# Order of turns put together from two schedules, and first-tile scores as 64-query products, in a two-layer kernel

## Chip, cores and metric

One core of a Trainium2 chip. The metric is the device time of one execution in microseconds; the kernel is run several times and the median stands for it.

## What is computed

Two layers, each a product of two branches that is added to the stream. Layer 0 has gated slot attention (two linear recurrences over 256 steps, here done in chunks of 8) times the silu of a mixture of 16 experts and a shared one. Layer 1 has a linear-attention encoder of 4 layers times the silu of a local-attention network of 2 layers:

```python
x = L0_attn_x                       # (8, 256, 128): batches, tokens, width
xn = _layernorm(x)
s = _L0_attn_ref(xn, ...)           # gated slot attention
g = _silu(_L0_ffn_ref(xn, ...))     # 16 experts, 8 chosen, one shared
x = x + s * g
xn = _layernorm(x)
s = _L1_attn_ref(xn, ...)           # encoder, 4 layers
g = _silu(_L1_ffn_ref(xn, ...))     # local attention, windows of 64, 2 layers
x = x + s * g
```

The scores of local attention, which the change touches, are

```python
bk = look_around(bk)                                 # a window's keys and those of the one before
sim = jnp.einsum('bhwid,bhwjd->bhwij', bq, bk)       # 64 queries against 128 keys
mask = (i < j) | (i > j + WINDOW) | (j == -1)
sim = jnp.where(mask, -finfo.max, sim)
attn = softmax(sim)
```

## The kernel before

All 8 batches of 256 tokens go through both layers. The tokens of a batch are two tiles (`t` = 0, 1) of 128.

Each engine has a set of generators, one for each stream of work: in layer 0 `g` (slot attention), `r` (its read-out, one batch behind) and `m` (the experts); in layer 1 `a` and `b` (two encoder pipelines), `s` (scores of local attention), `x` (the rest of local attention and its feed-forward); and small ones, `n` (layer norm), `p` (norm of layer 1's input), `i` (layer 1's setup on GpSimd), `c`, `o`, `q`, `z`. A generator gives out its instructions up to its next `yield`; this is one turn. The strings in `TURNS` say, engine by engine, whose turn comes next. So the order of an engine's queue is a string written out by hand, and the engines meet only through semaphores. An instruction that waits holds up all that stands behind it in its engine's queue.

In layer 0 the turns of one batch that the change moves are these. TensorE, `r`: `near_v` (L550), `far0`, `far1` (L565: 32 trace records each; `far1` reuses the banks that `far0` filled), `read` (L579), `og_t` (L586), `attn` (L593). Slot attention, `g`: `mid0`, `mid1` (L429, needs the softplus of ScalarE, L684), `decay` (L435), `near` (L448), `spread0`, `spread1` (L459), eight state turns (L479), `state_t` (L492), and at the next batch's start `x_t` (L390) and `fg1` (L398). Experts, `m`: `in` (L606, L607) and `out` (L615). DVE, `r`: `near_w` (two turns, L956), `far` (L964: one for each of the four banks, empties it), its reduction (L968), the sum with the norm's square mean `og_ms` (L972 to L979), `og` (L982); `g`: `to_mid` (L885), `qk_near` (L896, empties the `near` banks), `q_spread` (L905), the scans (L919); `m`: `hid` (L1011, L1013). GpSimd, `m`: `y` (L829, L832), which adds up the experts' parts; `r`: `og_rms` (L817); `g`: `q_heads` (L805), `v_keep` (L811). ScalarE: `part` (L746), the experts' tanh (L737), `og_t` (L723).

The setup stream `i` on GpSimd starts with two turns. The first waits for the tables of layer 1 and converts the identity and the window mask to bf16 (`ident_b`, `window_b`, L1599, L1600), which TensorE needs only for layer 1's scores. The second waits for the encoder's weights and adds one to some of the encoder's biases (L1604, L1605). These loads are issued on SyncE (L228 to L232) after batch 1's `kv_chunks` copies (L354).

In layer 1's `scores`, TensorE computes for each of 16 turns (8 batches, 2 layers) the scores of tile 0 and of tile 1, 8 heads each in two PSUM banks. Heads lie in pairs on the two halves of the partitions, so a product has 64 rows. Tile 0 takes all 128 queries against keys 0 to 127 in one product (L1369, `q_t` is the stationary operand, 64x128); tile 1 takes 64 queries at a time (L1371, 64x64), since each half sees other keys. A float32 product is two records of the trace. A bf16 product of the identity with the mask (L1374) closes each bank.

## Time and profile before

| | us |
|---|---|
| median of 3 runs | 1210.05 |
| lowest, highest | 1206.33, 1212.98 |
| the profiled execution | 1206.74 |
| its span, first to last instruction | 1204.1 |
| mean granted share of TensorE's clock in it | 0.968 |

The profiled execution's time includes 2.6 us outside its span. Layer 0 fills the span up to about 500 us, layer 1 begins there and overlaps with its end. Times in the rows are microseconds from the span's start. A timeline row gives start, duration, engine, line, operation, tile written and tiles read, and the number of instructions merged; in brackets stands the time that the engine was idle before it and what ended that.

### The profile page before, as it was taken

What the parts mean: (1) busy time and instruction counts of PE and PEld (TensorE: products, weight loads), DVE (VectorE), ACT (ScalarE), POOL (GpSimd) and SP (SyncE); (2) the same over time, 40 slices, a digit from 0 to 9 for tenths busy, and PEclk for the clock granted to TensorE, in tenths of its full rate; (3) what the DMA queues carried; (4) which work ended last, traced back from release to release, by engine and by line L of the source; (5) the groups of instructions that cost most, each with busy time, mean ns of one, the idle gap of its engine ahead of it and who ended that gap; (6) DMA issues with size and microseconds to landing.
All of it is one profiled execution on the core that took longest, in us unless ns stands there. A gap on an engine that the chain in (4) does not pass through costs nothing.

```text
span 1204.1 us, 26796 instructions
## 1 busy us (share of the span) xinstructions
PE 1059.1 (88%) x10016; PEld 777.0 (65%) x10032; DVE 958.6 (80%) x2142; ACT 692.9 (58%) x1724; POOL 583.8 (48%) x542
## 2 busy tenths in 40 slices
PE   4987998989999999698899899889988989997987
PEld 3665776767776777466656666466665655764664
DVE  2767778888878887889987977698796888779885
ACT  4362647474747464465666566556766657556453
POOL 3033232333233332747855667367665568275542
PEclk8998999999999999889989999899999999999999
DMA  5021000010001000100500000000000000000001
GB/s 180 2 65 53 12 2 23 2 24 2 15 2 24 2 15 2 36 15 18 176 6 8 13 12 10 3 12 12 10 12 3 13 12 10 3 11 12 19 22 36
DMA packets 25566, 27.25 MB, mean 23 GB/s; under 512 B 8496, under 2 KB 20288, under 8 KB 25440
## 3 DMA queue, kind: packets, MB, share of 16 engines
q1 hardware_dynamic: 25008, 24.77, 7.3%
q8 instruction: 81, 1.33, 0.4%
q10 hardware_dynamic: 432, 0.79, 0.2%
q14 instruction: 45, 0.37, 0.1%
HBM read 16.11 MB, written 2.10 MB: 15 GB/s over the span
## 4 chain that ended last, share of the span: by engine, by line
PE 49%; DVE 26%; ACT 10%; issue 8%; POOL 3%; another core or an unknown queue 1%; DMA 1%; POOLq 0%; SPq 0%; DVEq 0%; ACTq 0%
PE bank L615 4%; PE bank L1342 4%; PE bank L1314 4%; PE bank L606 4%; PE bank L607 3%; PE bank L1306 3%; PE bank L479 3%; ACT sim L1530 3%; PE bank L565 2%; PE bank L1449 2%; DVE l_sq L1787 2%; DVE norm L1783 1%; DVE l_sq L1793 1%; PE bank L459 1%
## 5 line engine op out<-in xcount | busy, mean ns | idle before, releaser
L832 POOL TENSOR_TENSOR y<-y,part 128x256 f32<-128x256 f32 x128 | 97.5, 762 | 231.2 <-ACT part L746 229.2
L746 ACT ACTIVATE part<-bank,mix 128x128 f32<-128x128 f32 x272 | 85.2, 370 | 89.5 <-PE bank L615 80.9
L1640 POOL TENSOR_TENSOR l_turned<-l_qk,l_rot 128x256 f32<-128x256 f32 x128 | 117.0, 945 | 14.1 <-ACT l_qk L1508 14.1
L1648 POOL TENSOR_TENSOR sim<-sim,sim_rec 128x1024 f32<-128x1024 f32 x32 | 60.6, 1897 | 99.6 <-DVE sim_rec L1824 99.6
L1644 POOL TENSOR_TENSOR rnorm<-norm,half_pow 128x16 f32<-128x16 f32 x32 | 105.9, 3308 | 2.6 <-DVE norm L1784 1.2
L1342 PE MATMUL bank<-l_w,l_h 128*128 128x512 f32 x192 | 93.0, 612 | 5.4 <-ACT l_h L1502 4.2
L615 PE MATMUL bank<-w_down_t,hid 128*128 128x128 f32 x544 | 89.8, 290 | 6.4 <-DVE hid L1013 5.5
L615 PEld LDWEIGHTS bank<-w_down_t,hid 128*128 128x128 f32 x544 | 76.7, 195 | 25.5 <-issue 15.7
L737 ACT ACTIVATE tanh_g<-bank 128x256 f32<-128x256 f32 x136 | 53.0, 389 | 65.4 <-PE bank L607 55.3
L1530 ACT ACTIVATE sim<-sim 128x128 f32<-128x128 f32 x256 | 75.2, 296 | 22.0 <-DVE sim L1818 21.9
L606 PE MATMUL bank<-xn_t,w_in_t 128*128 128x256 f32 x272 | 86.8, 401 | 0.2 <-issue 0.2
L607 PE MATMUL bank<-xn_t,w_in_t 128*128 128x256 f32 x272 | 82.2, 384 | 0.0
L1623 POOL TENSOR_TENSOR e_rstd<-e_var,half_pow 128x4 f32<-128x4 f32 x32 | 39.1, 1222 | 78.1 <-DVE e_var L1169 77.9
L1011 DVE SCALAR_TENSOR_TENSOR hid<-tanh_g,bank 128x256 f32<-128x256 f32 x136 | 55.7, 410 | 17.4 <-ACT tanh_g L737 16.4
L1783 DVE TENSOR_REDUCE norm<-l_sq 128x16 f32<-128x1024 f32 x32 | 38.9, 1216 | 36.3 <-ACT l_sq L1512 36.3
L1306 PE MATMUL bank<-e_h,e_w 128*128 128x512 f32 x128 | 63.1, 607 | 2.8 <-ACT e_h L1487 2.4
L1173 DVE TENSOR_SCALAR e_n<-x_enc,e_mom,e_rstd 128x128 f32<-128x128 f32 x128 | 61.7, 542 | 3.9 <-POOL e_rstd L1623 3.8
L1013 DVE TENSOR_TENSOR hid<-hid,bank 128x256 f32<-128x256 f32 x136 | 57.2, 420 | 4.7
L1342 PEld LDWEIGHTS bank<-l_w,l_h 128*128 128x128 f32 x192 | 32.7, 192 | 39.8 <-issue 17.8
L607 PEld LDWEIGHTS bank<-xn_t,w_in_t 128*128 128x128 f32 x272 | 52.8, 194 | 7.5
L1524 ACT ACTIVATE l_q_t<-bank 128x512 f32<-128x512 f32 x32 | 19.1, 595 | 60.2 <-PE bank L1352 60.2
L1441 PE MATMUL bank<-l_s,l_wm 128*128 128x512 f32 (+1 forms) x96 | 48.5, 618 | 5.3 <-ACT l_o L1562 3.9
(262 smaller groups left out, 2943.2 us busy)
## 6 DMA issues: line engine op xcount, KB each, us to landing
l_v<-l_v SPq DMA_DIRECT2D x32, 128.0 KB, 2.3
e_w<-L_attn_w SPq DMA_DIRECT2D x4, 768.0 KB, 7.2
w_in_t<-L_ffn_w_in SPq DMA_DIRECT2D x4, 512.0 KB, 5.9
kv_chunks<-kv SPq DMA_DIRECT2D x128, 16.0 KB
l_wm<-L_ffn_w SPq DMA_DIRECT2D x2, 789.0 KB, 8.3
l_w<-L_ffn_w SPq DMA_DIRECT2D x2, 768.0 KB, 9.5
w_down_t<-L_ffn_w_down SPq DMA_DIRECT2D x4, 256.0 KB, 6.4
e_row<-L_attn_row SPq DMA_DIRECT2D x2, 512.0 KB, 5.6
```

The costliest lines, as they stand in the source:

```text
L606: pe.matmul(M.tile(job)[:, 0:T], w_in_t[:, e, 0, :], h, start=True, stop=True)
L607: M.is_filled(pe.matmul(M.tile(job)[:, T:2 * T], w_in_t[:, e, 1, :], h, start=True, stop=True), job)
L615: last = pe.matmul(M.tile(job)[:, t * D:(t + 1) * D], hid[:, n % 2, t * P:(t + 1) * P], w_down_t[:, e, :], start=True, stop=True)
L746: last = act.activation(part[:, n % 2, t, :], M.tile(job)[:, t * D:(t + 1) * D], ACT.Copy, scale=mix[:, p, t, e:e + 1])
L832: ins = pool.tensor_tensor(y[:, p], y[:, p], part[:, n % 2], ALU.add)
L1173: last = dve.tensor_scalar(dst[:, t, :], x[:, t, :], mom[:, t, 0:1], rstd[:, t:t + 1], ALU.subtract, ALU.mult)
L1306: bank.is_filled(pe.matmul(bank.tile(job)[:], w1[:, k * P:(k + 1) * P], e["h"][:], start=True, stop=True), job)
L1342: Lo.is_filled(pe.matmul(Lo.tile(job)[:], l_h[:, t * P:(t + 1) * P], l_w[lf][:, a * INNER:(a + 1) * INNER], start=True, stop=True), job)
L1530: last = act.activation(sim[:, t, h, :], sim[:, t, h, :], ACT.Exp, accum_out=sim_sum[:, t, h:h + 1])
L1640: last = pool.tensor_tensor(turned[:, t, hs, to], qk[:, t, hs, src], by, ALU.mult)
L1644: pool.tensor_tensor(rnorm[:, t, :], norm2[:, t, :], half_pow[:], ALU.pow).then_inc(SL["rnorm"], 1)
L1648: pool.tensor_tensor(sim[:, t], sim[:, t], sim_rec[:, t].unsqueeze(2).to_broadcast([P, FH, P]), ALU.mult).then_inc(SL["weights"], 1)
```

## The change

The first tile's scores are computed as the second's are: sixteen products of 64 queries on quarters of the array where there were eight of 128 queries. The strings of turns differ for four engines. In words: on GpSimd the first two turns of `i` move from within batch 0's experts (before `y` number 7 and before number 9) to behind the last one (number 16), and `og_rms` of batches 3 and 4 comes earlier; on TensorE `far1` of batch 1 comes two turns earlier, `far0` of batches 2 to 5 comes to stand between the experts' `in` and `out`, `far1` of batches 3 and 5 in front of `mid0`, `read` earlier in batches 3, 4 and 5 (in batch 4 directly behind `far1`), and `og_t` and `attn` of batch 3 earlier, away from the next batch's start; on DVE the matching steps of the read-out move with them, and `near_w` of batches 2 to 5 goes ahead of `hid` number 1; on ScalarE the copy `og_t` of batch 3 and the first tanh of batch 4. SyncE's order stays.

```diff
                     for j in range(NB):
-                        for i in range(2 if t else 1):
+                        for i in range(2):
+
+                            keys, at = slice(WIN * (i + 1) if t else 0, WIN * (i + 1) + P if t else P), slice(j * P, (j + 1) * P)
                             for a, job in enumerate(jobs):
-                                rows, at = slice(FDH * a, FDH * (a + 1)), slice(j * P, (j + 1) * P)
-                                if t == 0:
-                                    pe.matmul(Lo.tile(job)[:, at], q_t[rows, j, 0:P], k_t[rows, j, 0:P], start=(j == 0), stop=False)
-                                else:
-                                    pe.matmul(Lo.tile(job)[WIN * i:WIN * (i + 1), at], q_t[rows, j, P + WIN * i:P + WIN * (i + 1)],
-                                              k_t[rows, j, WIN * (i + 1):WIN * (i + 1) + P], start=(j == 0), stop=False)
+                                rows = slice(FDH * a, FDH * (a + 1))
+                                pe.matmul(Lo.tile(job)[WIN * i:WIN * (i + 1), at], q_t[rows, j, t * P + WIN * i:t * P + WIN * (i + 1)],
+                                          k_t[rows, j, keys], start=(j == 0), stop=False)
...
     "tensor": (
...
-        "gggrggmmmrmrgggmmgmrmgmmgmmgmgmmgmgmmmmgrgmmgmgmmgggggmgggmmmmmggggggrggmmmmrrgggmmgmrgmmmgmmgmgmmmgrgmmmgmgmm"
-        "mmgrgmmgggmgmgmmgggmmmmmggggggrggmmmmrgggmmgmrgmmgmmgmgmmmmgrgmmmmggmmgmgmmmgggmgmgmmgggmmmrmmgggrgggrggmmmmrr"
-        "gggmmgmrgmmmgmmgmgmmmgrgmmmgmgmmmmgrgmmgggmgmgmmgggmmmmmggggggrggmmmmrgggmmgmrgmmgmmgmgmmmmgrgmmmmggmmgmgmmmgg"
+        "gggrggmrmmmrgggmmgmrmgmmgmmgmgmmgmgmmmmgrgmmgmgmmgggggmgggmmmmmggggggrggmmrmmrgggmmgmrgmmmgmmgmgmmmgrgmmmgmgmm"
+        "mmgrgmmgggmgmgmmgggmmmmmggggggrggmmrmmrgggmmgmrgmmmgmmgmgmmmgrgmmmgmgmmmmgrgmmgggmgmgmmgggmmmmmggggggrggmmrmmr"
+        "rgggmmgmgmmgmmgmgmmmmgrgmmmgmgmmmmgrgmmgggmgmgmmgggmmmmmggggggrggmmrmmrgggmmgmrgmmmgmgmgmmmmggmmmmggmmgmgmmmgg"
...
     "gpsimd": (
-        "connggmmmmmmngmgimrmimmmmmmmmmmggmmrmmmmmmmmmmmmmggmnmmmrmmmmmmmmmmmmmggmpmmmmmmmmrmmmmmmmmggmmmmrmmmmmmmmmmmm"
+        "connggmmmmmmngmgmrmmmmmmmmmiimmggmmrmmmmmmmmmmmmmggmnmmmrmmmmmmmmmmmmmggmpmmmrmmmmmmmmmmmmmggmmrmmmmmmmmmmmmmm"
```

The lines of DVE and ScalarE are changed in the same way for the steps named above.

## Rows read from the trace of the kernel before

**Rows 1.** The page: its first line, TensorE's and others' busy time, the granted clock.

```profile
span 1204.1 us, 26796 instructions
PE 1059.1 (88%) x10016; PEld 777.0 (65%) x10032; DVE 958.6 (80%) x2142; ACT 692.9 (58%) x1724; POOL 583.8 (48%) x542
PEclk8998999999999999889989999899999999999999
```

**Rows 2.** The page's part 4: the chain that ended last, shares by engine.

```profile
PE 49%; DVE 26%; ACT 10%; issue 8%; POOL 3%; another core or an unknown queue 1%; DMA 1%; POOLq 0%; SPq 0%; DVEq 0%; ACTq 0%
```

**Rows 3.** That chain in order of time, 40 to 130 us: start, duration, what.

```profile
75.66 12.71 issue
```

**Rows 4.** Timeline of GpSimd (POOL), 60 to 110 us.

```profile
75.26 0.40 POOL L811 COPY v_keep<-kv 128x256 f32<-128x256 f32 x1
88.39 0.30 POOL L1599 CAST ident_b<-layer_tables 128x128 bf16<-128x128 f32 x1 [12.73 <-DMA lnf_b<-L_attn_lnf_b]
88.63 0.40 POOL L1600 CAST window_b<-layer_tables 128x256 bf16<-128x256 f32 x1
...
89.67 2.93 POOL L817 TENSOR_TENSOR og_rms<-og_ms,half_pow 128x16 f32<-128x16 f32 x1
...
93.49 1.42 POOL L1604 TENSOR_SCALAR e_row<-e_row 128x256 f32<-128x256 f32 x1 [0.19 <-DMA e_w<-L_attn_w]
94.88 0.22 POOL L1605 TENSOR_SCALAR bq<-e_col 128x2 f32<-128x2 f32 x1
```

**Rows 5.** Timeline of SyncE's DMA issues (SPq), 60 to 130 us.

```profile
71.18 11.60 SPq L354 DMA_DIRECT2D kv_chunks<-kv  x16
...
85.20 0.43 SPq L230 DMA_DIRECT2D e_w<-L_attn_w  x1
```

**Rows 6.** Timeline of DVE, 60 to 110 us.

```profile
81.50 0.18 DVE L979 TENSOR_SCALAR og_ms<-og_ms 128x16 f32<-128x16 f32 x1
...
92.64 0.94 DVE L982 TENSOR_TENSOR og<-og,og_rms 128x256 f32<-128x256 f32 x1 [9.64 <-POOL og_rms L817]
...
94.90 1.40 DVE L896 TENSOR_TENSOR qk_near<-bank,tables 128x256 f32<-128x256 f32 x4
```

**Rows 7.** Timeline of TensorE (PE), 60 to 110 us.

```profile
95.79 1.99 PE L459 MATMUL bank<-qk_t,tables 64*64 64x256 f32 x16 [8.70 <-DVE qk_near L896]
```

**Rows 8.** Windows: stretch, length, busy time by engine, granted clock, DMA share, GB/s.

```profile
95.80:100.30 4.50, 4.50 (x25) 3.20 (x26) 3.29 (x8) 1.01 (x3) 0.31 (x1) 0.50 0.01 4
```

**Rows 9.** Timeline of TensorE in batch 2's read-out, 195 to 209 us.

```profile
200.90 2.03 PE L565 MATMUL bank<-v_state,slot_q_t 64*64 64x128 f32 x32 [1.48 <-DVE far L964]
202.86 3.59 PE L429 MATMUL bank<-softplus,tables 128*128 128x512 f32 x4
```

**Rows 10.** Timelines of TensorE in the read-outs of batches 3, 4 and 5.

```profile
262.95 1.99 PE L429 MATMUL bank<-softplus,tables 128*128 128x512 f32 x4 [1.29 <-ACT softplus L684]
...
322.55 2.04 PE L565 MATMUL bank<-v_state,slot_q_t 64*64 64x128 f32 x32 [1.48 <-DVE far L964]
...
383.01 1.98 PE L429 MATMUL bank<-softplus,tables 128*128 128x512 f32 x4 [1.28 <-ACT softplus L684]
...
408.29 0.67 PE L479 MATMUL bank<-kv_chunks,to_mid 64*64 64x128 f32 x16 [0.87 <-DVE k_state L919]
```

**Rows 11.** Timeline of DVE in batch 4's read-out, 318 to 334 us.

```profile
324.70 0.69 DVE L964 TENSOR_TENSOR far<-bank,tables 128x512 f32<-128x512 f32 x1 [0.97 <-PE bank L565]
```

**Rows 12.** Timelines of TensorE at the starts of two batches (`fg1` behind `x_t`).

```profile
251.50 0.43 PE L398 MATMUL bank<-xn_t,w_fg 128*64 128x256 f32 x1 [0.74 <-ACT xn_t L649]
...
311.06 0.43 PE L398 MATMUL bank<-xn_t,w_fg 128*64 128x256 f32 x1 [0.30 <-ACT xn_t L649]
```

**Rows 13.** Timelines of TensorE around score blocks: tile 0, tile 1, tile 0.

```profile
558.20 1.16 PE L1369 MATMUL bank<-l_k_t,l_q_t 64*128 64x128 f32 x16
...
567.70 1.10 PE L1371 MATMUL bank<-l_k_t,l_q_t 64*64 64x128 f32 x32
...
602.84 2.08 PE L1369 MATMUL bank<-l_k_t,l_q_t 64*128 64x128 f32 x16 [0.83 <-ACT l_k_t L1524]
```

## What is predicted, and from what

> **What bounds the kernel now.** I read the page first, the chain of waits next, and last the timelines around each changed turn. The page [rows 1] shows TensorE busy for 88% of the span, DVE for 80%, ScalarE and GpSimd well below. The chain that ended last lies for 49% on TensorE and 26% on DVE [rows 2]. So the program is a long TensorE queue with holes, and an edit is worth what it takes from a hole, or from a TensorE operation. The clock digits [rows 1] show a second loss: after a hole the granted clock may fall to its lower level, 1.2 instead of 2.4 GHz, and the work behind it takes twice as long.
>
> The largest hole in the layer-0 part is at 87 to 96 us. On the chain it reads as 12.71 us of "issue", from 75.66 us on, ahead of GpSimd's work [rows 3]. GpSimd's own rows tell what it is [rows 4]: after `v_keep` its next turn is `i`, which converts `ident_b` and `window_b` for layer 1, and it waits 12.73 us there for table loads. These are not even issued before the sixteen `kv_chunks` DMAs, which hold the queue from 71.18 for 11.60 us [rows 5]. Behind the waiting turn stands `og_rms` of batch 0. Its operand `og_ms` was ready at 81.68, but the result came at 92.60. DVE stands still for it for 9.64 us with `to_mid` and `qk_near` queued behind [rows 6]; TensorE needs `qk_near`'s evacuation for its next bank and stands still for 8.70 us [rows 7]. In the 4.5 us after it the granted clock is 0.50 [rows 8].
>
> **The change part by part.**
>
> *GpSimd's setup turns.* `i` (masks) and `i` (bias of layer 1) move from the middle of batch 0's experts to behind `y` number 16. The wait goes: `og_rms` can start when `og_ms` is there, at 81.68, and takes 2.93, so it ends at 84.6 instead of 92.6, 8.0 us earlier. What is late next: ScalarE's and TensorE's own work ahead, which ended by 87.1, so TensorE's hole shrinks from 8.70 to about 0.7. Then the clock has no reason to fall, and 4.5 us of work at half rate is 2.25 us saved. Together 10.25 us; the bounds are 8.0 (the low stretch comes elsewhere) and 8.70 + 2.25 = 10.95. In their new place the two turns cost GpSimd 0.3 + 0.4 + 1.4 + 0.2 = 2.3 us [rows 4]. By then (about 104 us) the tables and `e_w`, issued at 85.20 and there by 93.49, have landed, so no wait is added. Queued behind them is only `y` 0 of the next batch, which waits for ScalarE's first `part` anyway: cost nothing. If that cover were gone it would be 2.3 us. The `kv_chunks` DMAs that TensorE's first state turn needs are all issued by 82.8 [rows 5], before the hole even began.
>
> *Read-out of batch 2.* TensorE ran `far0` and `far1` back to back, and `far1` waited 1.48 us until DVE had emptied `far0`'s banks. Behind this hole the clock fell, and the four `mid` products took 3.59 us [rows 9] against 1.98 or 1.99 for the same ones elsewhere [rows 10]. The change puts one expert's `out` and a later one's `in` between the two, and pulls `near_w` on DVE ahead of `hid` so that `far0` can start early. I count 1.48 + 1.6 = 3.1 us; lower bound 0, if DVE, which now has the same work in less time, is late by as much.
>
> *Batches 3 to 5.* In batch 3 TensorE waits 1.29 us for ScalarE's softplus ahead of `mid0`, in batch 5 1.28 us [rows 10]. `far1` (2.0 us) now stands in front of `mid0` and fills these: 1.29 and 1.28. In batch 5 the reduction of `far` comes forward too, and with it goes what delayed the scans; 0.87 us of TensorE waiting for `k_state` [rows 10] may go. I take half, 0.4. In batch 4 the hole of 1.48 us [rows 10] is spread as in batch 2, but `read` now follows `far1` directly and must wait for one evacuation of `far`, 0.69 us [rows 11], so 0.8 is left. Against it, `attn` of batch 3 leaves the batch boundary, where it covered a wait for `xn_t`: with it that wait was 0.30, without it 0.74 [rows 12], so 0.4 is lost. On GpSimd `og_rms` (2.93 us) of batches 3 and 4 moves ahead of some `y` additions; the queue behind it is `y`, which on this engine mostly waits for ScalarE, so nothing. ScalarE's moved `og_t` copy and `tanh`: nothing. Sum of the three batches: 1.3 + 0.8 - 0.4 + 1.7 = 3.4 us; bounds 0 and 1.29 + 1.48 + 1.28 + 0.87 = 4.9.
>
> *Scores of the first tile.* Eight products of 64x128 queries become sixteen of 64x64, in each of 16 turns; each product is two records of the trace. The second tile's block has exactly the new shape and count: 32 records in 1.10 us, against 1.16 for the 16 records of the old one, both at full clock [rows 13]. So 16 x 0.06 = 1.0 us of TensorE, about half of it on the path (TensorE's share of the chain): 0.5 us. The two halves of the array that run beside each other now stream 128 keys per product just as before, so there is no reason for more. Bounds: the dearest 32 records of quarters in this trace are those of `far`, 2.03 us [rows 9], which would add 0.87 x 16 = 14 us of TensorE, half of it, 7, on the path. I take the nearer row, same line form, same operands: 0.5 gained. The block at low clock took 2.08 [rows 13]; for the new shape no row shows it, and I take the same.
>
> Sum: 10.25 + 3.1 + 3.4 + 0.5 = 17.2 us. Against the profiled execution (1206.74, span 1204.1) this gives 1189.5. The profiled time lies 3.3 under the median of the three runs; the mean of all four is 1209.0, and 1209.0 - 17.2 = 1191.8, which I predict.
>
> The page "TensorEngine Tiling (Array Packing)" of the Trainium skill, in its table under Theoretical Speedup, promises up to a factor of two where a dimension is 64 or less, which the queries now are. The trace doesn't agree: 1.10 against 1.16. Its rule as a mechanism of this kernel is the third rival below.
>
> **The rivals.**
>
> 1. *The quarters take the clock down.* If each of the 16 new blocks were followed by one low stretch as long as that at the `mid` products (1.6 us lost), this would cost 26 us: 1191.8 + 26 = 1218, slower than before. It cancels the gain from the eleventh block on. Against it: sixteen blocks of this shape run already, and the one at 567.70 is at full rate with no low stretch behind it in sight. Chance 0.02.
> 2. *Another wait takes the place of GpSimd's.* DVE or ScalarE is behind by the same amount at 88 us, and only half of the 10.25 is gained, or batches 2 to 5 give nothing because DVE's moved steps arrive late. One of them: 1197 to 1199; both: 1203. For it: DVE is busy for 80%. Against it: in that hole DVE itself stands still for 9.64 us. Both together 0.05; one alone is inside the forecast.
> 3. *The quarters halve the first tile's block.* 16 x 0.58 = 9 us of TensorE, half on the path: 1187; all of it: 1182. Against it stands the 1.10 us row. Chance 0.06.
> 4. *The quarters cost as `far` does.* 7 to 14 us back: 1199 to 1206. Chance 0.04.
> 5. *The turns do nothing*, since the date of the end is set by something that doesn't move (a load, a store): 1209. Nothing of the chain shows it; 0.03.
> 6. *More than the sum*: the shifted program loses other low stretches as well, in layer 1 above all: under 1184. Chance 0.05.
>
> **How the numbers follow.** The forecast, 1184 to 1200, has 0.75; the predicted time is its middle value by the sum. The low end adds the upper bounds (10.95 + 3.1 + 4.9 + 1.0 = 20, so 1189) and five microseconds for low stretches that come and go with small shifts. The high end takes 8.0 for the first part, 1.5 for all read-outs, and nothing for scores: 1199.5; one more for the spread of runs (1206.3 to 1213.0). With rival 3 and half of 4 this holds 8 in 10: 1183.5 to 1201. A measurement here can tell about 0.5%, 6 us. Faster by more than that (below 1204): forecast, 2, 3, 6 and half of 4, 0.93; within: 0.05; slower: 0.02.
>
> **What would show it.** GpSimd without the 12.73 us wait, `og_rms` right behind `og_ms`; TensorE's hole at 87 us under 1 us and the clock full there; the converted masks at about 104 us without a wait. No hole over 0.5 us ahead of `far1` in batches 2 and 4 and of `mid0` in 3 and 5; a new one of up to 0.8 us ahead of `read` in batch 4. First-tile score blocks of 1.05 to 1.15 us. I am wrong if the hole at 87 us is still several microseconds long with another releaser, if the distance gained by 500 us (about 17) has shrunk at the end, or if the first-tile blocks take near 2 us at full clock.

## The result, and the profile after

| | before | after |
|---|---|---|
| median of the runs of the comparison, us | 1209.43 (8 runs) | 1198.94 (8 runs) |
| lowest, highest | 1200.84, 1212.98 | 1194.92, 1203.51 |
| profiled execution, its span | 1206.74, 1204.1 | 1194.92, 1192.3 |
| mean granted share of TensorE's clock | 0.968 | 0.976 |

The ratio is 0.993, 95% interval 0.9908 to 0.9952. The change gains 10.5 us between the medians and 8.5 by the ratio; 17.2 were forecast. The time lies inside the range, 7.1 us above the value predicted.

The page of the changed kernel: its first line, busy time and granted clock, the chain's shares.

```profile
span 1192.3 us, 27308 instructions
...
PE 1055.3 (89%) x10272; PEld 771.2 (65%) x10288; DVE 958.0 (80%) x2142; ACT 694.8 (58%) x1724; POOL 583.6 (49%) x542
...
PEclk8999999999999999799999999999999989999999
...
PE 51%; DVE 26%; ACT 9%; issue 7%; POOL 3%; another core or an unknown queue 1%; DMA 1%; POOLq 0%; SPq 0%; DVEq 0%; ACTq 0%
```

Against [rows 1, 2] the 256 records more are the quarters. The chain is the same mix. What changed is dates, so I set the start dates of the same turns side by side, in both traces. In layer 0 a **stage** is the stretch from one batch's `x_t` product (L390) to the next one's; the read-out of batch n lies in the stage that batch n + 1 begins.

| stage (read-out in it) | before, us | after, us | gain | forecast |
|---|---|---|---|---|
| start to batch 1's `x_t` | 64.5 | 61.1 | 3.5 | 0 |
| 0 (setup turns) | 67.04 | 57.73 | 9.3 | 10.25 |
| 1 | 56.57 | 56.56 | 0 | 0 |
| 2 | 62.23 | 60.16 | 2.1 | 3.1 |
| 3 | 59.57 | 59.34 | 0.2 | 1.3 |
| 4 | 60.50 | 60.97 | -0.5 | 0.4 |
| 5 | 60.24 | 59.09 | 1.15 | 1.7 |
| batch 7's `x_t` to the first score block of layer 1 | 82.17 | 82.32 | -0.15 | 0 |
| first score block of layer 1 to the end | 691.3 | 695.1 | -3.8 | 0.5 |

The first line is start-up, which the change doesn't touch. Without it layer 0 is 12.3 us shorter in stages 0 to 5. One execution of each kernel says less than it seems to here: there are eighteen traces, of before, of after and of each run below, and where the order of a stage is the same, its length is too, except for stretches of low clock. Stage 0 takes 67.0 to 68.0 us in the four traces with the wait on GpSimd and 57.7 in the fourteen without (59.1 in two of them). Stage 2 in the order of before takes 62.2 in this trace and 60.64 in two others, so 1.6 of the 2.1 us are the clock of this one execution.

**Setup turns.** GpSimd, timeline of the changed kernel, 60 to 112 us.

```profile
71.79 0.40 POOL L811 COPY v_keep<-kv 128x256 f32<-128x256 f32 x1
...
78.77 2.93 POOL L817 TENSOR_TENSOR og_rms<-og_ms,half_pow 128x16 f32<-128x16 f32 x1 [1.02 <-DVE og_ms L979]
...
101.94 0.29 POOL L1598 CAST ident_b<-layer_tables 128x128 bf16<-128x128 f32 x1
102.17 0.40 POOL L1599 CAST window_b<-layer_tables 128x256 bf16<-128x256 f32 x1
102.55 1.07 POOL L1603 TENSOR_SCALAR e_row<-e_row 128x256 f32<-128x256 f32 x1
```

The wait of 12.73 us [rows 4] is gone, `og_rms` runs behind `og_ms`, and the two setup turns run without a wait at 101.9. DVE and TensorE behind it, timelines of the same kernel:

```profile
81.73 0.94 DVE L982 TENSOR_TENSOR og<-og,og_rms 128x256 f32<-128x256 f32 x1 [2.18 <-POOL og_rms L817]
```

```profile
84.69 1.09 PE L459 MATMUL bank<-qk_t,tables 64*64 64x256 f32 x16 [1.04 <-DVE qk_near L896]
```

DVE's wait fell from 9.64 to 2.18 us, TensorE's from 8.70 to 1.04 [rows 6, 7], and `spread` takes 1.09 us instead of 1.99. The window that answers [rows 8] (stretch, length, busy time by engine, granted clock, DMA share, GB/s):

```profile
84.69:89.20 4.51, 4.51 (x47) 2.97 (x48) 4.24 (x11) 1.40 (x4) 0.73 (x1) 1.00 0.94 369
```

**Read-outs of batches 2 and 4.** TensorE, timelines of the changed kernel, batch 2 (first two rows) and batch 4, for [rows 9, 10].

```profile
187.64 2.04 PE L565 MATMUL bank<-v_state,slot_q_t 64*64 64x128 f32 x32 [0.80 <-DVE far L964]
189.61 1.98 PE L429 MATMUL bank<-softplus,tables 128*128 128x512 f32 x4
...
295.98 0.43 PE L398 MATMUL bank<-xn_t,w_fg 128*64 128x256 f32 x1 [0.74 <-ACT xn_t L649]
...
306.31 2.03 PE L565 MATMUL bank<-v_state,slot_q_t 64*64 64x128 f32 x32
309.29 2.04 PE L579 MATMUL bank<-v_keep,near_w 64*64 64x16 f32 x64 [0.95 <-DVE far L964]
311.27 1.98 PE L429 MATMUL bank<-softplus,tables 128*128 128x512 f32 x4
...
318.39 1.09 PE L459 MATMUL bank<-qk_t,tables 64*64 64x256 f32 x16 [0.38 <-DVE qk_near L896]
```

In batch 2 the hole ahead of `far1` is 0.80 instead of 1.48, and the clock behind it stays up. In batch 4 the old hole is gone, and three others stand in its place: 0.95 ahead of `read`, 0.38 ahead of `spread0`, 0.74 instead of 0.30 at the start of the stage [rows 12]. The last one costs nothing there. These are the rows of before and then of after:

```profile
309.94 0.38 PE L390 MATMUL bank<-tables,xn 128*128 128x128 f32 x2
310.16 0.61 PE L593 MATMUL bank<-w_out,og_t 128*128 128x128 f32 x4
```

```profile
294.85 0.38 PE L390 MATMUL bank<-tables,xn 128*128 128x128 f32 x2
```

With `attn` behind `x_t`, `fg1` starts 1.12 us after `x_t` (311.06), and without it 1.13 us after (295.98): `attn` only filled the wait for `xn_t`. DVE's rows tell what `read` waits for:

```profile
306.26 1.22 DVE L968 TENSOR_REDUCE far_sum<-far 128x128 f32<-128x1024 f32 x1
308.46 1.29 DVE L964 TENSOR_TENSOR far<-bank,tables 128x512 f32<-128x512 f32 x2 [0.97 <-PE bank L565]
309.85 1.22 DVE L968 TENSOR_REDUCE far_sum<-far 128x128 f32<-128x1024 f32 x1
311.10 0.42 DVE L1011 SCALAR_TENSOR_TENSOR hid<-tanh_g,bank 128x256 f32<-128x256 f32 x1
```

`read` writes a bank that `far1` has just filled. DVE can't empty it before `far1` ends at 308.34, and nothing stands between them on TensorE.

**Scores.** TensorE, timeline of the changed kernel: tile 0, tile 1, tile 0 at the low clock, for [rows 13].

```profile
542.37 1.10 PE L1370 MATMUL bank<-l_k_t,l_q_t 64*64 64x128 f32 x32
...
551.88 1.10 PE L1370 MATMUL bank<-l_k_t,l_q_t 64*64 64x128 f32 x32
...
587.05 1.98 PE L1370 MATMUL bank<-l_k_t,l_q_t 64*64 64x128 f32 x32 [0.83 <-ACT l_k_t L1523]
```

The first tile's block takes 1.10 for 1.16, and 1.98 for 2.08 at the low clock.

**Layer 1.** The lead over the trace of before stays between 15.6 and 15.9 us up to 980 us of that trace; then stretches of low clock that the trace of before doesn't have take 4 us back. Two of them, windows of the changed kernel:

```profile
1095.20:1098.50 3.30, 3.30 (x5) 1.14 (x4) 3.23 (x12) 1.38 (x2) 2.40 (x3) 0.50 0.00 0
1146.40:1149.70 3.30, 3.30 (x15) 3.30 (x16) 2.12 (x7) 0.00 (x0) 2.90 (x4) 0.50 0.04 8
```

### The profile page after: what moved, and what is told of

Read it like the earlier page. It is cut to its first block, busy times and chain, and to the rows that moved or that the text cites. A ratio compares the mean times of both kernels' runs of the same rounds, so it can differ in the third digit from the quotient of the medians.

```text
span 1192.3 us, 27308 instructions
## 1 busy us (share of the span) xinstructions
PE 1055.3 (89%) x10272; PEld 771.2 (65%) x10288; DVE 958.0 (80%) x2142; ACT 694.8 (58%) x1724; POOL 583.6 (49%) x542
## 4 chain that ended last, share of the span: by engine, by line
PE 51%; DVE 26%; ACT 9%; issue 7%; POOL 3%; another core or an unknown queue 1%; DMA 1%; POOLq 0%; SPq 0%; DVEq 0%; ACTq 0%
PE bank L615 4%; PE bank L1342 4%; PE bank L1314 4%; PE bank L606 4%; PE bank L607 3%; PE bank L479 3%; PE bank L1306 3%; ACT sim L1529 2%; PE bank L565 2%; PE bank L1448 2%; DVE l_sq L1786 2%; DVE sim_max L1811 2%; DVE l_sq L1792 1%; DVE norm L1782 1%; PE bank L1440 1%
## 5 line engine op out<-in xcount | busy, mean ns | idle before, releaser
L1647 POOL TENSOR_TENSOR sim<-sim,sim_rec 128x1024 f32<-128x1024 f32 x32 | 60.6, 1896 | 99.5 <-DVE sim_rec L1823 99.5
L1523 ACT ACTIVATE l_q_t<-bank 128x512 f32<-128x512 f32 x32 | 19.1, 596 | 60.6 <-PE bank L1352 60.6
L1352 PE MATMUL bank<-layer_tables,l_qk 128*128 128x128 f32 x256 | 37.1, 289 | 19.2 <-DVE l_qk L1794 19.2
```

The costliest lines, as they stand in the source:

```text
L1647: pool.tensor_tensor(sim[:, t], sim[:, t], sim_rec[:, t].unsqueeze(2).to_broadcast([P, FH, P]), ALU.mult).then_inc(SL["weights"], 1)
```

## The experiments

Sixteen kernels ran, in four groups (e1 to e4, e5 to e8, e9 to e12, e13 to e16), each group on another chip. Each ratio is against the kernel before, run in the same group.

| kernel | runs | median, us | ratio (95%) |
|---|---|---|---|
| e1_setup | 6 | 1195.47 | 0.9911 (0.9881 to 0.9941) |
| e2_scores | 12 | 1206.45 | 0.9984 (0.9964 to 1.0005) |
| e3_reads | 12 | 1205.43 | 1.0002 (0.9974 to 1.0031) |
| e4_order | 4 | 1192.29 | 0.9874 (0.9852 to 0.9896) |
| e5_after2 | 6 | 1193.70 | 0.9902 (0.9876 to 0.9927) |
| e6_order2 | 5 | 1191.72 | 0.9886 (0.9869 to 0.9904) |
| e7_batch4 | 5 | 1190.91 | 0.9864 (0.9842 to 0.9887) |
| e8_handoff | 12 | 1198.29 | 0.9947 (0.9918 to 0.9976) |
| e9_reads_b4 | 12 | 1203.36 | 0.9954 (0.9931 to 0.9976) |
| e10_batch4b | 6 | 1188.91 | 0.9838 (0.9806 to 0.9870) |
| e11_after3 | 6 | 1199.26 | 0.9903 (0.9867 to 0.9939) |
| e12_batch4_order | 6 | 1193.34 | 0.9886 (0.9850 to 0.9922) |
| e13_dose | 12 | 1206.81 | 0.9986 (0.9955 to 1.0017) |
| e14_norm2 | 6 | 1192.25 | 0.9864 (0.9832 to 0.9897) |
| e15_after4 | 6 | 1197.21 | 0.9904 (0.9867 to 0.9941) |
| e16_order3 | 12 | 1203.19 | 0.9947 (0.9917 to 0.9978) |

### The parts alone

**e1_setup**: the kernel before with GpSimd's setup turns moved.

```diff
-"connggmmmmmmngmgimrmimmmmmmmmmmggmmrmmmmmmmmmmmmmggmnmmmrmmmmmmmmmmmmmggmpmmmmmmmmrmmmmmmmmggmmmmrmmmmmmmmmmmm"
+"connggmmmmmmngmgmrmmmmmmmmmiimmggmmrmmmmmmmmmmmmmggmnmmmrmmmmmmmmmmmmmggmpmmmmmmmmrmmmmmmmmggmmmmrmmmmmmmmmmmm"
```

> The kernel before with one edit: the first two turns of the setup stream on GpSimd go behind y number 16 of batch 0. Theory A (each part is worth what TensorE's start dates in layer 0 show, and these add): against before, batch 2 starts 9.3 us earlier (8.7 of hole down to 1.0, and 1.7 of low clock), the date of every later turn keeps this, ratio about 0.992. Theory B (the hole only moves: DVE or ScalarE is late next): batch 2 starts less than 5 us earlier, ratio above 0.996.

Measured: -0.9% in the ratio, -11.2 us between the medians of the group. Its TensorE timeline, and a window of it:

```profile
88.41 1.09 PE L459 MATMUL bank<-qk_t,tables 64*64 64x256 f32 x16 [1.05 <-DVE qk_near L896]
...
193.21 2.03 PE L565 MATMUL bank<-v_state,slot_q_t 64*64 64x128 f32 x32 [1.48 <-DVE far L964]
195.18 1.98 PE L429 MATMUL bank<-softplus,tables 128*128 128x512 f32 x4
```

```profile
110.90:114.30 3.40, 3.40 (x40) 3.07 (x40) 2.78 (x14) 2.26 (x5) 0.00 (x0) 0.50 0.09 24
```

The hole shrinks as in the changed kernel. Stage 0 takes 59.09 instead of 67.04 us, 8.0 less; the changed kernel's 57.73 has not the low stretch of the window. So batch 2 starts 7.7 us earlier, less than the 9.3 that theory A expected and more than B's 5. From batch 4 on the dates are 9.3 us earlier, but only because stage 2 takes 60.64 here and 62.23 in the trace of before. By the ratios (0.9911, against 0.990 to 0.993 in the four runs of the changed kernel) and by the stages this one move is most of the change's gain. The last two rows of the timeline also correct the reading of batch 2: the hole of 1.48 us is here in full, and the `mid` products behind it run at full rate, 1.98 us; e2's trace shows the same. A hole of this size is followed by the low clock in one execution and not in another.

**e2_scores**: the kernel before with the first tile's scores in quarters (the code part of the change).

> The kernel before with the first tile's scores as sixteen products of 64 queries, its order of turns unchanged. Theory A (the part is worth nothing; what was lost in layer 1 is low clock that comes by chance): first-tile blocks take 1.04 instead of 1.09 us at full clock, ratio 1.000 within 0.002, as much low clock as before. Theory C (quarters draw the clock down): one to three more low stretches in layer 1, 2 to 5 us slower, ratio 1.002 to 1.004.

Measured: no difference that can be told from nothing. From layer 1's first score block to the end the traces show 691.4 us, against 691.3 before. Start to next start, a block takes 1.04 instead of 1.09 us, and none of it arrives at the end.

**e3_reads**: the kernel before with the read-outs' order of the change on all four engines, setup turns as before.

```diff
-"gggrggmmmrmrgggmmgmrmgmmgmmgmgmmgmgmmmmgrgmmgmgmmgggggmgggmmmmmggggggrggmmmmrrgggmmgmrgmmmgmmgmgmmmgrgmmmgmgmm"
+"gggrggmrmmmrgggmmgmrmgmmgmmgmgmmgmgmmmmgrgmmgmgmmgggggmgggmmmmmggggggrggmmrmmrgggmmgmrgmmmgmmgmgmmmgrgmmmgmgmm"
...
```

> The kernel before with all moved turns except the two of the setup stream on GpSimd, scores as before. Theory A: 2.1 us gained in batch 2 (0.7 of hole, 1.6 of low clock, some given back), 0 in batches 3 and 4 together, 1.1 in batch 5, so batch 7 starts 3 us earlier and the ratio is 0.9975. Theory D (the prediction's sizes are right once the rest is undisturbed): 6.5 us, ratio 0.9946.

Measured: ratio 1.0002. The trace does show stages 2 to 5 some 3 us shorter than in the trace of before, and 1.6 of that is again the low clock of that one trace, so 1.4 us are the order's own. The median of the group is 1.2 us lower and the ratio shows nothing; three of the twelve executions took 1213.6 to 1216.3 us, more than 5 us above every other run of it. A gain in the dates of one trace that is missing from the median was the first sign of a cost that comes in some executions only.

**e4_order**: the change without the quarters.

> The changed kernel with the first tile's scores as before: the order of turns alone. Theory A: same as the changed kernel, ratio to before 0.990 to 0.993, layer-0 dates equal to it within 0.1 us. Theory C: 4 us faster than the changed kernel, ratio 0.987 to 0.989.

Measured: 0.9874, layer 0 shorter by 12.3 us with the start-up laid aside, the same as the changed kernel's 12.3. The ratio alone, from four executions, stood where theory C had it; e16 below answers that. By the dates the whole gain is the order's, and in layer 0.

### The changed kernel again, and two versions of it

**e5_after2**: the changed kernel once more. **e6_order2**: e4 once more.

> The changed kernel again, beside the order alone on the same chip. Theory A (the quarters cost nothing): both differ by less than 3 us in the median, and the longer time of either goes with a lower mean clock. Theory C (the quarters cost, in connection with the new order): this one is 4 to 6 us slower than the order alone, with more low clock in layer 1.

> The order of turns alone again, beside the changed kernel. Theory A: ratio to before 0.989 to 0.993, as the changed kernel's. Theory C: 0.987.

The two came out within 2 us of each other, 1193.70 and 1191.72. e5's profiled execution took 1202.57 us, the highest of its six. TensorE in batch 4, then windows before, in and behind the stretch:

```profile
313.83 2.88 PE L579 MATMUL bank<-v_keep,near_w 64*64 64x16 f32 x64 [0.95 <-DVE far L964]
316.64 3.78 PE L429 MATMUL bank<-softplus,tables 128*128 128x512 f32 x4
320.21 3.46 PE L435 MATMUL bank<-tables,softplus 128*128 128x32 f32 x16
```

```profile
300.00:314.70 14.70, 13.07 (x195) 9.33 (x195) 12.39 (x37) 11.39 (x21) 4.84 (x7) 1.00 0.12 25
314.75:328.40 13.65, 13.65 (x84) 9.60 (x80) 5.61 (x12) 5.07 (x11) 3.83 (x3) 0.50 0.03 5
328.40:340.00 11.60, 11.28 (x120) 8.42 (x120) 10.38 (x20) 5.04 (x15) 3.47 (x5) 1.00 0.01 2
```

The same hole of 0.95 us as above, and 0.92 us later the clock falls to 1.2 GHz for 13.65 us. The stage takes 67.4 us instead of 61.0, so 6.4 us are lost. The first profile of the changed kernel had the same hole and full clock behind it. The Trainium skill, "TensorE: Matmul & The Clock Gate", Terms, prices throttled time at half its length here, which is 6.8; in this stretch, where TensorE had no idle time, the trace agrees.

**e7_batch4**: the changed kernel with batch 4 laid out as its batch 2 is, on TensorE, DVE and GpSimd: one `out` and one `in` between `far0` and `far1` as before, `read` behind `near` instead of directly behind `far1`, two `hid` between `far`'s steps on DVE, `og_rms` two `y` later.

```diff
-"rgggmmgmgmmgmmgmgmmmmgrgmmmgmgmmmmgrgmmgggmgmgmmgggmmmmmggggggrggmmrmmrgggmmgmrgmmmgmgmgmmmmggmmmmggmmgmgmmmgg"
+"gggmmgmrgmmmgmmgmgmmmgrgmmmgmgmmmmgrgmmgggmgmgmmgggmmmmmggggggrggmmrmmrgggmmgmrgmmmgmgmgmmmmggmmmmggmmgmgmmmgg"
...
-"gmggmgmrggmmggmmggmmggmmgmggggmrmrmgmgmrrmnrrrrrrmmrgggmggmrggmmggmmggmmggmmggmmgmggggmrmrmgmgmrrmprrprmmrrrgg"
+"gmggmgmrggmmggmmggmmggmmgmggggmrmrmgmgmrrmnrrrrmmrrgggmrgmggmgmrggmmggmmggmmggmmgmggggmrmrmgmgmrrmprrprmmrrrgg"
```

> The changed kernel with batch 4's turns laid out as it lays out batch 2's: read not directly behind far1 but behind near, and DVE and GpSimd as there. Theory E (read's wait of 0.95 us and qk_near's 0.38 in batch 4 are what ate the gain there): these two go, a hole of 0.8 as in batch 2 stands ahead of far1, and batch 5 starts 0.5 to 0.8 us earlier against batch 4's start. Theory F (batch 4 lost because attn of batch 3 no longer covers the wait for xn_t): nothing changes, under 0.1 us.

```profile
306.80 2.04 PE L565 MATMUL bank<-v_state,slot_q_t 64*64 64x128 f32 x32
308.77 1.99 PE L429 MATMUL bank<-softplus,tables 128*128 128x512 f32 x4
```

Both holes are gone and the stage takes 59.33 us, 1.64 less. That is more than the 0.5 to 0.8 of theory E, since the hole of 0.8 us that it expected ahead of `far1` isn't there. The time is the lowest so far, 0.9864.

**e8_handoff**: an attempt on the largest hole that is left, where layer 1 begins (5.76 us ahead of L1352 at 489.27 in the changed kernel, waiting for DVE's `l_qk`): the last `y` of batch 6, the silu behind it, routing steps of batch 7 and its `near_v` are pulled in between layer 1's first turns on the four engines.

```diff
-"mggmpmmmmmmmmrmmmmmmmmggmmrmmmmmmmmmmmmmiomssssmamsmsmpmmsmsmsmsmmmmmmrmmmobspsxssssxiixassbssssxasbsssssxxass"
+"mggmpmmmmmmmmrmmmmmmmmggmmrmmmmmmmmmmmmmiomssmssamsmsmpmmsmsmsmsmmmmmmrmmmobspsxssssxiixassbssssxasbsssssxxass"
...
```

> The changed kernel with the handover from layer 0 to 1 loosened: on GpSimd y number 16 of batch 6 goes ahead of the second tile's rotation, on ScalarE silu, route and the first tanh of batch 7 go ahead of the q and k copies, on DVE the routing steps of batch 7 between the two rotations, on TensorE near_v of batch 7 between the two pairs of transposes. Theory G (the holes of 5.76 and 3.25 us there are a chain through GpSimd's rotation that other work only waits beside): the 3.25 us hole shrinks by about 1.1, TensorE reaches batch 7's first out about 2 us earlier, and the end comes 1 to 4 us earlier. If the chain itself is delayed by the inserted work, it is 1 us later instead.

The idea failed, by a wait in a queue. ScalarE and TensorE of e8:

```profile
485.04 0.42 ACT L768 ACTIVATE silu_y<-y 128x256 f32<-128x256 f32 x1 [3.51 <-POOL y L832]
...
485.44 0.38 ACT L737 ACTIVATE tanh_g<-bank 128x256 f32<-128x256 f32 x1
485.70 1.06 ACT L1511 ACTIVATE l_sq<-l_qk 128x1024 f32<-128x1024 f32 x1
```

```profile
491.89 1.97 PE L1352 MATMUL bank<-layer_tables,l_qk 128*128 128x128 f32 x8 [8.40 <-DVE l_qk L1794]
```

The silu that was pulled forward waits 3.51 us for GpSimd's `y`, and `l_sq`, the start of the chain that the hole waits for, stands behind it. The hole grows from 5.76 to 8.40 us and layer 1 starts 3.1 us later. It still has batch 4's hole of 0.95 us, and its twelve executions fall in two sets: seven from 1194.5 to 1198.6 us, five from 1205.8 to 1210.2.

### Is it batch 4?

**e9_reads_b4**: e3 with batch 4 laid out as in e7, nothing else; the diff is that of e7, on e3.

> The read-out turns of batches 2, 3 and 5 as the change orders them and batch 4 grouped as its batch 2 is (the turns r r ahead of the expert's first products), on the kernel before: setup turns and scores as before. It is the earlier run with the read-outs alone, with one thing altered, the layout of batch 4. Theory H (batch 4's new holes ate the read-outs' gain, directly and by the low clock that they draw in some executions): without them the dates of layer 0 are about 4.5 us earlier than in the kernel before with start-up laid aside, no execution shows a low stretch in batch 4, and the time is 3 to 5 us below the kernel before, ratio 0.996 to 0.9975, against 1.0002 with batch 4 as the change has it. Rival I (the read-outs' gain in layer 0 is given back later whatever batch 4 does): ratio 0.999 to 1.001. Rival J (setup's low stretch and hole at 84 us take the gain with them: with the setup as before the later stages draw more low clock): some executions still 6 to 10 us above the others.

Measured: 0.9954 against e3's 1.0002, 4.5 us below the kernel before in the same group, as theory H has it, highest execution 1208.1 against 1216.3. e3 ran in another group, and the intervals of the two overlap by a hair. The twelve executions still reach over 9.7 us, so rival J isn't excluded. The stages of batches 2 to 5 take 60.16, 59.33, 59.33 and 59.10 us, 4.6 less than in the trace of before, 1.6 of it the low clock of that trace. The setup hole is still 9.05 us long in it, so the two parts are independent of each other.

**e10_batch4b**: e7 once more. **e11_after3**: the changed kernel once more. **e12_batch4_order**: e7 with the scores as before.

> The changed kernel with batch 4 grouped as its batch 2 is, in more executions. Theory H: about 1191 us, ratio to the kernel before 0.985 to 0.988, and all executions within 8 us of each other, none with a low stretch at 310 to 330 us. Rival K (the low stretch comes by chance and not from the hole in batch 4): about one execution in three lies 6 to 9 us above the rest, and the median moves to 1193 to 1196 us.

> The changed kernel once more, beside the version with batch 4 regrouped. Theory H: about one execution in three at 1201 to 1204 us and the others at 1191 to 1196; a profile that shows a low stretch at 313 to 330 us goes with the slower ones, one without it with the faster. Rival K: slower executions come with low stretches elsewhere (start-up, the handoff, the last 130 us) and batch 4 keeps full clock in them.

> The changed kernel with batch 4 grouped as its batch 2 is and with the first tile's scores as before, in whole products of 128 queries. Beside the same order with the scores in quarters it prices these on the best version. Theory L (quarters bring nothing where the vector engine sets the pace of local attention): the same time within 1.5 us, 1190 to 1192 us. Rival M (the quarters cost time in the last 130 us, where the profile of the changed kernel had two low stretches that the order alone did not have): 1187 to 1189 us. Rival N (they bring their 0.05 us in each of the score blocks of layer 1 after all): 1192 to 1194 us.

In one group 1188.91 with batch 4 regrouped and 1199.26 without; all six executions of e10 lie from 1187.2 to 1193.7. But e11 contradicts half of theory H: its profiled execution took 1199.09 and has full clock in batch 4. What it has is a start-up at the low clock, and the longer end of layer 1: 695.3 us from the first score block, with two low stretches like those of the first profile. Windows from 16 to 42 us, of the changed kernel's first profile, of e11 and of e7:

```profile
16.00:42.00 26.00, 18.32 (x168) 11.40 (x166) 13.55 (x35) 14.18 (x25) 4.05 (x7) 0.87 0.16 49
```

```profile
16.00:42.00 26.00, 19.16 (x120) 11.67 (x118) 8.78 (x29) 12.49 (x19) 3.63 (x5) 0.61 0.15 47
```

```profile
16.00:42.00 26.00, 18.32 (x166) 11.59 (x165) 13.00 (x34) 13.71 (x24) 4.01 (x6) 1.00 0.16 49
```

The two stretches near the end of e11:

```profile
1099.60:1103.00 3.40, 3.40 (x5) 1.29 (x4) 3.33 (x12) 1.28 (x2) 2.67 (x3) 0.50 0.00 0
1150.80:1154.20 3.40, 2.98 (x13) 2.98 (x14) 2.24 (x10) 0.00 (x0) 3.04 (x5) 0.50 0.03 6
```

The granted clock is 0.87, 0.61 and 1.00 in the same stretch, and batch 1 begins at 61.1, 65.5 and 61.6 us. So three things make an execution long: the start-up, which any kernel has (3 to 5 us), the end of layer 1 (3 to 4 us), and batch 4 (6.4 us in e5). The first two together gave 1199.1 in e11. e12 came out 4.4 us above e10: by its median where rival N put it; but its six executions reach from 1187.2 to 1199.3, so this alone says little.

### More of the suspected cause

**e13_dose**: the changed kernel with batch 4's arrangement in batches 3 and 5 too: `read` directly behind `far1` on TensorE, and on DVE `hid` 2 and 3 behind `far`'s last reduction.

```diff
-"mmgrgmmgggmgmgmmgggmmmmmggggggrggmmrmmrgggmmgmrgmmmgmmgmgmmmgrgmmmgmgmmmmgrgmmgggmgmgmmgggmmmmmggggggrggmmrmmr"
+"mmgrgmmgggmgmgmmgggmmmmmggggggrggmmrmmrrgggmmgmgmmmgmmgmgmmmgrgmmmgmgmmmmgrgmmgggmgmgmmgggmmmmmggggggrggmmrmmr"
...
-"ggmggmggmmggmmggmggmgmggggmrmrmgmgmrrmnnrrrrmmrrgggmrgmggmgmrggmmggmmggmmggmmgmggggmrmrmgmgmrrmprrprmmrrrgggmr"
+"ggmggmggmmggmmggmggmgmggggmrmrmgmgmrrmnnrrrrmmrrgggmrgmggmgmrggmmggmmggmmggmmgmggggmrmrmgmgmrrmprrprrrrmmgggmr"
...
```

**e14_norm2**: e7 with the normalization `n` of the next pair moved behind the first half of `far` on DVE in batch 2. **e15_after4**: the changed kernel as the control. **e16_order3**: e4 once more.

> The changed kernel with its batch-4 arrangement made in batches 3 and 5 too: the read product directly behind the far products on the tensor engine, the two hid products of the vector engine behind the far reductions. Theory H (such a wait costs its own length and, in some executions, a low-clock stretch behind it): holes of about 1 us and 0.4 us in each of batches 3, 4 and 5, layer 0 2 to 4 us longer by the holes, and stretches of 3.4 to 13.65 us of low clock in layer 0 in half or more of the executions, so that the median is 5 to 12 us above the changed kernel in the same call, about 1202 to 1209 us. Rival K (low stretches come by chance and the holes cost only their length): 2 to 4 us above it, 1199 to 1202 us, and no low stretch between 250 and 400 us in the profile.

> The version with batch 4 regrouped, and in batch 2 the normalization of the next pair moved on the vector engine behind the first half of the far products, as batches 3 and 5 have it. Theory P (the 0.80 us hole before far1 in batch 2 is a wait for the vector engine's far product, which stands behind a normalization that nobody needs yet): the hole goes, batch 2 takes 59.3 to 59.4 us instead of 60.16, and the time is 0.8 us below that of the same kernel without it, 1188 to 1190 us, ratio to the kernel before 0.984 to 0.986. Rival Q (the normalization is late then and pushes red0 and far10 back): the hole moves to the read or to the near products, batch 2 stays within 0.2 us of 60.16.

> The changed kernel, as the control of this call. Its executions should again lie between 1190 and 1204 us with a median of 1194 to 1199. Theory R (the profile tells which stretches make an execution slow): an execution above 1198 us shows a start-up stretch of 17 us or more, or a stretch in batch 4 behind 313 us, or two short ones behind 1090 us; one below 1196 shows at most one of the three.

> The changed kernel's order with the scores as before. Theory L (quarters neither bring nor cost anything): the same median as the control within 2 us, once both have five or more executions, and executions above 1198 us in both. Rival M (quarters cost about 2 us in this order): 2 to 7 us below the control, and none above 1196 us, as in the nine earlier executions.

e13 took 1206.81, 9.6 us more than its control. Its TensorE rows in batch 3, and the window behind the hole:

```profile
254.87 2.04 PE L579 MATMUL bank<-v_keep,near_w 64*64 64x16 f32 x64 [0.95 <-DVE far L964]
256.84 3.47 PE L429 MATMUL bank<-softplus,tables 128*128 128x512 f32 x4
...
265.66 1.09 PE L459 MATMUL bank<-qk_t,tables 64*64 64x256 f32 x16 [0.38 <-DVE qk_near L896]
...
269.61 1.09 PE L459 MATMUL bank<-qk_t,tables 64*64 64x256 f32 x16 [0.49 <-DVE q_spread L905]
```

```profile
257.20:260.60 3.40, 3.40 (x7) 1.51 (x6) 1.79 (x4) 1.34 (x3) 0.00 (x0) 0.50 0.06 12
```

The same holes of 0.95 and 0.38 appear where the arrangement was put, with one more of 0.49. The stages of batches 3 and 5 grow by 3.8 and 2.8 us, 6.6 together, of which the low clock behind the first hole is about 1.7. Without it 4.9 are left, more than the 2 to 4 us expected of the holes alone, since `q_spread` is late too and, as in batch 4, regrouping costs something. Here a low stretch follows one of three such holes. Rival K, which expected none, doesn't hold; that 9.6 rather than 6.6 us are lost points to more such stretches in other executions, which no trace of mine shows. Batch 5 has 0.60 ahead of `far1` besides.

e14's hole ahead of `far1` in batch 2 is gone and the stage takes 59.33 instead of 60.16 (theory P), but the ratio, 0.9864, is not better than that of e7 and e10, 0.9864 and 0.9838: 0.8 us is below what these runs can tell. e15's profile took 1191.56 with a start-up of 6.83 us at the low clock and full clock in batch 4, as theory R has it. In e16 seven of twelve executions took 1202.6 to 1207.4 us. Its median is 6.0 us above the control's, where theory L had 2 at most and rival M 2 to 7 below, so neither number came. But the kernel with the old scores has long executions too, and with that rival M falls: the quarters are not what makes an execution long. The nine earlier ones, all at 1195.2 or less, had been a lucky draw, unless the groups differ, which I didn't separate.

### All executions together

| | executions | median, us | above 1200 us |
|---|---|---|---|
| the changed kernel (the first 8 runs, e5, e11, e15) | 26 | 1198.5 | 8 |
| its order with the old scores (e4, e6, e16) | 21 | 1195.2 | 7 |
| batch 4 regrouped (e7, e10, e12, e14) | 23 | 1191.8 | 0 |

With the holes of batch 4 there are 15 of 47 above 1200 us, without them none of 23 (the highest is 1199.3), where the regrouping's own gain is 1.6 us in batch 4. Even above 1201.6 there are 11 of 47. Seven of the 15 come from e16 alone.

The regrouped kernels differ in one thing more. All eighteen traces have the same hole of 1.01 us ahead of batch 6's `far0`. The row of the changed kernel, and windows behind the hole, of the changed kernel and of e7:

```profile
421.76 2.04 PE L565 MATMUL bank<-v_state,slot_q_t 64*64 64x128 f32 x32 [1.01 <-DVE near_w L956]
```

```profile
422.75:426.10 3.35, 3.35 (x28) 2.65 (x20) 2.58 (x4) 3.32 (x5) 0.48 (x2) 0.50 0.13 26
```

```profile
421.60:425.00 3.40, 3.40 (x44) 2.51 (x40) 2.61 (x4) 3.37 (x5) 0.49 (x2) 1.00 0.13 26
```

With the order of the change and batch 4's hole, nine traces of nine have the low clock there; with batch 4 regrouped, none of four. It costs 1.15 us (82.3 against 81.2 from batch 7's `x_t` to layer 1). So 2.8 us are in the dates and not 1.6; above 1202.8 there are still 9 of 47.

Each run also lists its mean granted clock, and (1 - clock) x 2 x span is its time at the low clock. A straight line through all executions of the kernels below, with one slope for all kernels, which is an assumption, gives 0.31 us of time for each us at the low clock. The kernels at the same 70 us of it, an estimate good to about 1 us:

| before | scores alone | reads alone | reads, batch 4 regrouped | setup alone | order alone | changed | changed, batch 4 regrouped |
|---|---|---|---|---|---|---|---|
| 1206.5 | 1206.1 | 1204.7 | 1202.2 | 1199.7 | 1198.1 | 1198.5 | 1194.9 |

By this table the quarters change nothing (1198.1 to 1198.5, and 1206.5 to 1206.1), the read-outs bring 1.8 us, and regrouping batch 4 brings 2.5 to 3.6 more, where the holes alone explain 1.6. A slope of 0.31 instead of one half says that much of the low clock falls where TensorE isn't what the end waits for; the 13.65 us of e5 cost 0.47 each, since layer 0 waits for TensorE.

## Why the prediction was right or wrong

The step that failed is the price of the moved read-outs. They stand in the sum with 6.5 us (3.1 for batch 2, 3.4 for batches 3 to 5). The two traces show 3.0, and 1.4 without the low stretch that the trace of before had behind its hole in batch 2 and that e1 and e2, in the same order, have not. The forecast took idle time that goes as time gained, put the regrouping at nothing, and counted one execution's low clock as the hole's own. The setup turns, six tenths of the sum, were read rightly.

**Setup turns, 10.25 forecast, 9.3 measured: right.** The hole, its cause, `og_rms`'s wait, DVE as the link and the low clock behind it were read rightly, and e1 shows the part alone, with 8.0 us in its stage and a low stretch at 110.9 us that takes the rest. The remaining hole is 1.04 us and not 0.7, and `to_mid`, which DVE still runs ahead of `qk_near`, is what it waits for. What I worked out for the two turns in their new place held: no wait there.

**Batch 2, 3.1 forecast, 2.1 measured: mis-sized.** I took the whole hole of 1.48 us; 0.80 is left, because the normalization of the next pair stands on DVE ahead of `far`'s product. e14 moves it and the hole goes. I had named a late DVE as the lower bound and not looked up which turn would be late. The forecast's own sign, no hole over 0.5 us ahead of `far1`, failed here. The 1.6 us for the clock came, but they are not the hole's price: with 1.48 us of hole the clock stayed up in e1 and e2, and the stage took 60.64. The order's own share is 60.64 - 60.16, 0.5 us.

**Batches 3 to 5, 3.4 forecast, 0.9 measured: the step that failed.** In batch 3 the hole of 1.29 us did go, as forecast, and 0.2 came of it. Three costs took the rest. `attn` moved into the stage with 0.64 us of its own; where it stood before, at the next stage's start, it filled a wait and cost nothing. I had charged 0.4 for that and in batch 4, where nothing was lost (1.12 us from `x_t` to `fg1` with it, 1.13 without). `in` and `out` together take 0.5 us more, start to next start, now that a read-out product stands between them. The remaining turns, `og_t` among them, take some 0.5 us more, while 0.57 us go (0.35 of them a wait) where `read` no longer stands among the state turns. I counted only idle time and gave the regrouping no price. In batch 4 I had put 0.8 us against the old hole of 1.48; it was 0.95 + 0.38, 1.33 us: with `read` gone from between `near` and `spread0`, `spread0` waits for `near`'s evacuation, which I missed. `in` and `out` take 0.36 us more there, `read` 0.13, and 0.15 is lost ahead of the first `out`, so the stage is 0.5 longer. In batch 5 1.15 of 1.7 came; the wait of 0.87 us for `k_state` became one of 0.25 for `q_spread`, better than the half that I took, and the regrouping took the rest.

**What I had not counted at all: holes that cost more in some executions.** The forecast treated the low clock behind a hole as part of the hole, there or not there. The runs show it as a chance. Batch 4's new arrangement puts an execution above 1200 us in 15 of 47; if each of these lost the 6.4 us of e5, it would be 2.0 us in the mean. An estimate with it: 12.3 us of layer 0, less the 1.6 of the clock in batch 2, less these 2.0, is 8.7, beside 8.5 by the ratio and 8.8 between the medians of all executions of before (1207.3, 80 runs) and of after. That the long executions are those with the stretch in batch 4 is not shown for each: it rests on one profile, on their absence in 23 executions without the hole, and on e13, where more such holes made the kernel slower than their length; no trace of another long one was taken.

**Scores, 0.5 forecast, 0 measured.** The block's new duration, 1.10 us, was read from the right row. That half of the gain would be on the path came from TensorE's share of the chain; the dates show none of it. That DVE's and ScalarE's softmax behind the blocks sets the pace there would explain it; no run tests that. Rival 3, by which quarters halve the block (the Trainium skill, "TensorEngine Tiling (Array Packing)", Theoretical Speedup, up to a factor of two for a dimension of 64 or less), doesn't hold here: 1.16 became 1.10, and each product still streams the same 128 keys, which is how I explain it. Rivals 1 and 4 (quarters take the clock down, or cost as `far` does) fall with e2 and with 1.10 us. Rival 2 came in part: other waits took 0.80 us in batch 2 and 1.33 in batch 4. Rivals 5 and 6 didn't come.

**The base.** I put the sum against 1209.0, the mean of the four times I had; over all 80 executions of the kernel before it is 1207.3. And "the distance gained by 500 us has shrunk at the end", which I had named as the sign of being wrong, is what the first profile shows, 15.8 to 11.8 us. Other profiles of the changed kernel give 691.9, 695.3 and 692.2 us for that part against 691.3, and e16, with the old scores, 695.1; so the 4 us come in some executions, and the quarters are not their cause. e11 and e16 have two low stretches behind 1095 us as the first profile has.

**What stays open.** Why the clock falls behind the same hole of 0.95 us in one execution and not in the next, and whether the long executions of e16, up to 1207.4, are all batch 4's. An estimate fits them: e5's profile took 1202.57 with a slow start-up and the stretch in batch 4; with the 3.4 us that e11's layer 1 is longer than e5's it would be 1206.0, and five of e16's took 1206.4 to 1207.4. No trace shows all three in one execution.

## What to carry to other kernels

A wait of one engine in front of a turn that others need (here 12.7 us for a load whose result is wanted 400 us later) is worth moving first, and the rows around the waiting instruction give its price to within 1 us. A hole that is filled is worth its length only minus what the regrouping costs on the same engine and minus the waits of the turns that move with it: count the new order's waits one by one, above all a product that reuses a bank directly behind the one that filled it. And a gain of a few us is judged by many executions: here batch 4 looked 0.5 us dearer in one trace, and regrouping it brought 2.5 to 3.6 us at equal low clock and the version that beats both kernels (e7 and e10, eleven executions, median 1190.1, ratios 0.9864 and 0.9838).

## What was not expected of the hardware

- The clock between 16 and 42 us differs from execution to execution of the same program: low for 0, 6.83, 17.07 or 20.48 us in the profiles, in every kernel alike. Batch 1's `x_t` begins at 60.6 to 61.8 us with the first two and at 64.5 to 66 with the others, so some 3 to 5 us of an execution's time are decided before the changed code runs.
- Of the three profiles with the hole of 1.48 us in batch 2, the trace of before has the low clock behind it (3.59 us for the `mid` products), e1 and e2 have not (1.98). Of the eighteen holes of 1.01 us ahead of batch 6's `far0`, one in each profile, eleven were followed by it. Of the twelve holes of 0.95 us ahead of `read` in the ten profiles that have them, two were followed by it: e5's for 13.65 us and one of e13's for 3.41.
- Thirty-two records on quarters of the array in place of sixteen on halves cost nothing: 1.10 against 1.16 us for a tile's block at the full clock, 1.98 against 2.08 at the low one.
